# LSTM recurrent products in two-part fp32r form, and vector work divided anew between VectorE and GpSimd

### What does this kernel compute?

```python
def _lstm_last(Wih, Whh, bih, bhh, xs):
    def step(carry, x_t):
        h, c = carry
        g = x_t @ Wih.T + h @ Whh.T + bias
        i, f, gg, o = jnp.split(g, 4, axis=-1)
        c = sigmoid(f) * c + sigmoid(i) * tanh(gg)
        h = sigmoid(o) * tanh(c)
        return ((h, c), None)
...
for p in range(1, MAX_SKIP + 1):                  # windows of 1, 2, 3, 4 tokens
    nw = T // p
    last = _lstm_last(Wih[p-1], Whh[p-1], bih[p-1], bhh[p-1], windows_of_p(h))
    h = h.at[:, arange(nw) * p + p - 1, :].set(last)
...
x2 = _layernorm(x1 + o, g2, be2)
m = gelu(x2 @ W1 + b1) @ W2 + b2
y = _layernorm(x2 + m, g3, be3)
x = _layernorm(x + y)
```

### Which lines change?

The recurrent weights of window lengths 2 to 4 (`U_high`, `U_low`) and the hidden state (`state_high`, `state_low`) are split into fp32r high and low parts, and each gate's recurrent product becomes three fp32r products: the low part of the state comes in last. VectorE makes all low parts and most high ones; `hidden_high` computes the product of gate and tanh a second time, rounded to fp32r, ahead of `hidden`. ScalarE makes two of the high parts of the state and two of the weights. At the end, four of the eight `m_gain3` and three of the four `t_x2` move from VectorE to GpSimd, `m_skip:2` moves the other way, and some copies and relus change between ScalarE and VectorE. The lists of all four engines are in a new order. The long lists are cut here to all of GpSimd's and eight lines of VectorE's around the last cells.

```diff
+def engine_of(word):
+    return [word in order.split() for order in (TENSOR, SCALAR, VECTOR, GPSIMD)].index(True)
+
+
+def after_switch(eng, sem, name, n, count=None):
+
+    if n > 0 and engine_of(f"{name}:{n}") != engine_of(f"{name}:{n - 1}"):
+        eng.wait_ge(sem, n if count is None else count)
...
 GPSIMD = """
     constants:0 causal:0 root:0 split_rows:0 rstd:0 rstd:1 rstd:2 rstd:3 rstd:4 rstd:5 rstd:6 rstd:7 t_rstd0:0
-    t_rstd0:1 t_rstd1:0 t_rstd1:1 t_rstd0:2 t_spread_inv:0 m_skip:0 m_skip:1 m_skip:2 t_rstd1:2 t_rstd0:3 t_rstd2:0
-    t_rstd1:3 t_spread_inv:1 t_spread_inv:2 m_skip:3 m_skip:4 m_skip:5 t_rstd2:1 m_skip:6 t_spread_inv:3 m_skip:7
-    t_rstd2:2 t_rstd2:3 m_rstd3:0 m_rstd3:1 m_rstd3:2 m_rstd3:3 m_rstd4:0 m_rstd3:4 m_rstd3:5 m_rstd4:1 m_rstd4:2
-    m_rstd3:6 m_rstd3:7 m_rstd4:3 m_rstd4:4 m_rstd4:5 m_rstd4:6 m_rstd4:7
+    t_rstd1:0 t_rstd0:1 m_skip:0 t_rstd0:2 m_skip:1 t_rstd1:1 t_spread_inv:0 m_skip:3 t_rstd0:3 t_rstd1:2 t_rstd2:0
+    t_rstd1:3 t_spread_inv:1 t_x2:0 m_skip:4 m_skip:5 t_rstd2:1 t_spread_inv:2 t_x2:1 m_skip:6 m_skip:7 t_spread_inv:3
+    t_rstd2:2 t_rstd2:3 m_rstd3:0 m_rstd3:1 m_gain3:0 t_x2:3 m_rstd3:2 m_rstd3:3 m_rstd4:0 m_gain3:2 m_gain3:3
+    m_rstd3:4 m_rstd3:5 m_rstd4:1 m_rstd4:2 m_rstd4:3 m_rstd3:6 m_rstd3:7 m_gain3:6 m_rstd4:4 m_rstd4:5 m_rstd4:6
+    m_rstd4:7
 """
 
...
+    hidden:14 hidden_low:14 fresh_part:9 hidden_high:9 fresh_kept:16 split_low:18 hidden:9 kept_part:16 hidden_low:9
+    hidden:16 hidden_high:16 hidden_low:16 split_low:13 fresh_kept:11 split_low:20 kept_part:11 hidden:11
+    fresh_kept:18 hidden_high:11 hidden_low:11 kept_part:18 hidden_high:18 hidden:18 hidden_low:18 fresh_kept:13
+    kept_part:13 hidden:13 copy_first:15 fresh_kept:20 kept_part:20 split_low:17 hidden:20 split_high:19 fresh_part:15
+    t_res0:0 hidden:15 hidden_high:15 hidden_low:15 t_stats0:0 t_moments0:0 split_low:19 fresh_kept:17 t_norm0:0
+    t_res0:1 kept_part:17 split_low:21 hidden_high:17 hidden:17 hidden_low:17 t_stats1:0 t_moments1:0 t_scale:0
+    fresh_kept:19 kept_part:19 t_shift:0 hidden_high:19 hidden:19 hidden_low:19 t_skip:0 t_stats0:1 t_moments0:1
+    fresh_kept:21 kept_part:21 hidden:21 t_norm0:1 t_res0:2 t_stats0:2 t_max:0 t_max:1 t_max:2 t_moments0:2 t_stats1:1
...
         W_high=sb("W_high", [P, SKIPS, GATES, P], F32R), W_low=sb("W_low", [P, SKIPS, GATES, P], F32R),
+        U_high=sb("U_high", [P, SKIPS - 1, GATES, P], F32R), U_low=sb("U_low", [P, SKIPS - 1, GATES, P], F32R),
...
+        token_low=[sb(f"token_low{n}", wide, F32R) for n in range(2)], state=sb("state", wide),
+        state_high=sb("state_high", wide, F32R), state_low=sb("state_low", wide, F32R))
...
+    def state_high(q):
+        if q > 1:
+            after_switch(dve, s["lw"]["state_high"], "high_U", q, q - 1)
+        dve.wait_ge(s["lstm_loaded"][1], 16)
+        nc.vector.tensor_copy(t["U_high"][:, q - 1], t["raw"][:, 1, q * GATES:(q + 1) * GATES, :]).then_inc(s["lw"]["state_high"], 1)
+
+    def state_low(q):
+        dve.wait_ge(s["lstm_loaded"][1], 16)
+        dve.wait_ge(s["lw"]["state_high"], q)
+        nc.vector.tensor_tensor(t["U_low"][:, q - 1], t["raw"][:, 1, q * GATES:(q + 1) * GATES, :], t["U_high"][:, q - 1],
+                                ALU.subtract).then_inc(s["lw"]["state_low"], 1)
+    return dict(low_W=low, high_W=high, high_U=state_high, low_U=state_low)
...
     def state_products(c):
         k, b = cell(c)
-        q = CELLS[k][0] - 1
-        pe.wait_ge(s["hidden"][b], k)
+        p, step = CELLS[k][0], kept_before(k + 1)
+        high, low = (view(L[n], k, b) for n in ("state_high", "state_low"))
         if b == 0:
-            pe.wait_ge(load["lstm_loaded"][1], 16)
-        for g in gates_of(k):
-            nc.tensor.matmul(bank(t, k, b, g), t["raw"][:, 1, q * GATES + g, :], view(L["state"], k, b), start=False, stop=True) \
+            pe.wait_ge(load["lw"]["state_low"], p - 1)
+        pe.wait_ge(s["state_split"][b], 2 * step - 1)
+
+        def high_products(g):
+            nc.tensor.matmul(bank(t, k, b, g), t["U_high"][:, p - 2, g, :], high, start=False, stop=False)
+            nc.tensor.matmul(bank(t, k, b, g), t["U_low"][:, p - 2, g, :], high, start=False, stop=False)
+
+        def low_product(g):
+            nc.tensor.matmul(bank(t, k, b, g), t["U_high"][:, p - 2, g, :], low, start=False, stop=True) \
                 .then_inc(s["gate_done"][b], 1)
+        *early, last = gates_of(k)
+        for g in early:
+            high_products(g)
+        pe.wait_ge(s["state_split"][b], 2 * step)
+        for g in early:
+            low_product(g)
+        high_products(last)
+        low_product(last)
     return dict(token_products=token_products, fill_products=fill_products, state_products=state_products)
 
 
...
+    def hidden_high(c):
+        k, b = cell(c)
+        act.wait_ge(s["hidden"][b], k + 1)
+        nc.scalar.activation(view(L["state_high"], k, b), view(L["state"], k, b), ACT.Copy).then_inc(s["state_split"][b], 1)
...
+    def hidden_high(c):
+
+        k, b = cell(c)
+        dve.wait_ge(s["tanh"][b], k + 1)
+        dve.wait_ge(s["gate_ready"][b], gates_before(k + 1))
+        vec.tensor_tensor(view(L["state_high"], k, b), view(L["gate"][O], k, b), view(L["gate"][I], k, b), ALU.mult) \
+            .then_inc(s["state_split"][b], 1)
+
+    def hidden_low(c):
+
+        k, b = cell(c)
+        dve.wait_ge(s["state_split"][b], 2 * kept_before(k + 2) - 1)
+        dve.wait_ge(s["hidden"][b], k + 1)
+        vec.tensor_tensor(view(L["state_low"], k, b), view(L["state"], k, b), view(L["state_high"], k, b), ALU.subtract) \
+            .then_inc(s["state_split"][b], 1)
+
...
+    def copy_m1(g):
+        after_switch(dve, g_["m1_copied"], "copy_m1", g)
+        dve.wait_ge(g_["m1_done"], g + 1)
+        after(dve, g_["h1_done"], g - 1)
+        nc.vector.tensor_copy(t["gcn"]["m1"][g % 2][:, :, :], t["psum"][B_M1[g]][:, :, :]).then_inc(g_["m1_copied"], 1)
+
+    def relu_2(g):
+        after_switch(dve, g_["h2_ready"], "relu_2", g)
+        dve.wait_ge(g_["h2_done"], g + 1)
+        nc.vector.tensor_scalar(group(t["H"], g), t["psum"][B_H2[g]][:, :, :], 0.0, None, ALU.max).then_inc(g_["h2_ready"], 1)
+    return dict(relu_1=relu_1, copy_m2=copy_m2, copy_m1=copy_m1, relu_2=relu_2)
...
+    def copy_pT(n):
+        g, h = divmod(n, HEADS)
+        after_switch(dve, s["pT_copied"], "t_copy_pT", n)
+        after(dve, s["mix_done"], g)
+        copy(B_PT[h], T["probT"][:, h], s["p_turned"], n + 1, s["pT_copied"])
...
+    def gain_2(g):
+        pool.wait_ge(s["norms"][2]["normed"], g + 1)
+        for j in range(GROUP // PART):
+            nc.gpsimd.tensor_tensor(half(t["x2"], g * GROUP // PART + j), half(T["res2"], j), over(t["rep"][:, 2, :], PART), ALU.mult) \
+                .then_inc(s["x2_ready"], 1)
+
...
+    def skip(i):
+        after_switch(dve, s["skip_ready"], "m_skip", i)
+        dve.wait_ge(tr_norm["normed"], i * PART // GROUP + 1)
+        nc.vector.tensor_tensor(M["skip"][i], half(t["X"], i), over(t["rep"][:, 5, :], PART), ALU.add) \
+            .then_inc(s["skip_ready"], 1)
...
+    def gain_3(i):
+        b = i % RING
+        after_switch(pool, s["gained"], "m_gain3", i)
+        pool.wait_ge(s["norms"][0]["normed"], i + 1)
+        nc.gpsimd.tensor_tensor(M["part"][:, b], M["part"][:, b], over(t["rep"][:, 4, :], PART), ALU.mult).then_inc(s["gained"], 1)
+
+    def residual_4(i):
+        b = i % RING
+        after_switch(pool, s["res4_ready"], "m_res4", i)
+        pool.wait_ge(s["gained"], i + 1)
+        pool.wait_ge(s["skip_ready"], i + 1)
+        after(pool, s["normed_a"], i - RING + 1)
+        nc.gpsimd.tensor_tensor(M["res4"][:, b], M["part"][:, b], M["skip"][i], ALU.add).then_inc(s["res4_ready"], 1)
+
...
```

More of the change, by code:

```diff
@@ new lines @@
+    mix:6 squaring:16 turn_probs:7 spread_1:0 sum_diagonal:17 mix:7 project_1:0 spread_1:1 squaring:17 spread_2:0
+    project_1:1 project_2:0 squaring:18 spread_2:1 spread_1:2 squaring:19 project_2:1 token_products:0 sum_diagonal:20
+    spread_1:3 squaring:20 project_1:2 token_products:2 project_1:3 spread_2:2 squaring:21 spread_2:3 project_2:2
+    squaring:22 token_products:4 sum_diagonal:23 project_2:3 squaring:23 token_products:6 state_products:6 squaring:24
+    token_products:1 squaring:25 rayleigh_product:0 token_products:3 token_products:8 rayleigh_sums:0
@@ new lines @@
+    t_project:3 t_mask:9 t_turn_probs:4 t_values:2 t_fill:8 t_mask:8 t_turn_probs:5 t_turn_probs:6 t_turn_probs:7
+    t_mask:11 t_mask:10 t_scores:2 t_turn_inv:1 t_mix:1 t_turn_x1:3 t_out:1 t_keys:3 t_queries:3 t_values:3
+    t_turn_probs:8 t_turn_probs:9 t_mask:13 t_mask:14 t_turn_probs:10 t_mask:15 t_mask:12 t_scores:3 t_turn_probs:11
+    m_turn:0 t_turn_inv:2 t_mix:2 m_turn:1 t_turn_probs:12 t_out:2 t_turn_probs:13 m_fill:0 t_turn_probs:14 m_up:0
+    t_turn_probs:15 m_turn:2 t_turn_inv:3 t_mix:3 m_turn:3 m_up:1 t_out:3 m_down:0 m_down:1 m_turn:4 m_up:2 m_up:3
@@ L125 @@
[L125 to L134, removed]
```

(86 more changed lines are left out.)

102 lines of the change are left out of this document (35 added, 67 removed).

### What does the profiler show before the change?

The page is one execution under the profiler, slowest core; times in us unless marked ns, Lnnn a source line. Parts: engine busy times, 40 slices in busy tenths (PEclk is TensorE's granted clock), DMA queues, the critical chain, the costliest instruction groups (busy, mean ns, idle before and its releaser), DMA issues.

```text
span 232.1 us, 4738 instructions; the slowest of 8 cores (231.1 to 232.1 us)
## 1 busy us (share of the span) xinstructions
PE 210.1 (91%) x1462; PEld 164.7 (71%) x1467; DVE 181.3 (78%) x640; ACT 164.0 (71%) x451; POOL 49.7 (21%) x81
## 2 busy tenths in 40 slices
PE   7799999999999999999999998996999998999900
PEld 3588988999885677665788786573868776798700
DVE  0479988997776577776556889979898896999994
ACT  1367798776977478858757745458569998949882
POOL 3085111113000000000000023003611215313763
PEclk9999999999999999999999999999999999999975
DMA  6999000000000000000000000000000000000023
GB/s 137 241 311 312 16 1 3 0 6 0 0 3 0 0 1 1 3 0 0 0 3 0 0 0 4 0 1 0 3 0 4 3 1 0 3 0 1 3 68 113
DMA packets 5321, 7.20 MB, mean 31 GB/s; under 512 B 1201, under 2 KB 3761, under 8 KB 5042
## 3 DMA queue, kind: packets, MB, share of 16 engines
q1 hardware_dynamic: 5008, 6.76, 10.2%
q10 hardware_dynamic: 290, 0.15, 0.3%
HBM read 5.85 MB, written 1.05 MB: 30 GB/s over the span
## 4 chain that ended last, share of the span: by engine, by line
PE 67%; DVE 13%; ACT 10%; issue 4%; DMA 4%; POOL 1%; ACTq 0%; DVEq 0%; POOLq 0%
PE bank L1119 8%; PE bank L1072 4%; PE bank L1094 4%; ACT raw L1378 4%; PE bank L1074 4%; PE bank L1073 4%; ACT gate L1136 3%; PE bank L686 3%; PE bank L722 3%; PE bank L552 3%; DMA adjs<-in_adjs_dram 3%; PE bank L1332 2%; DVE mlp_st L304 2%; PE bank L1313 2%; PE bank L433 2%
## 5 line engine op out<-in xcount | busy, mean ns | idle before, releaser
L1136 ACT ACTIVATE gate<-bank,cols 128x256 f32<-128x256 f32 (+2 forms) x78 | 41.1, 563 | 14.0 <-PE bank L1119 11.7
L1578 POOL TENSOR_TENSOR tr_rstd<-tr_mv,half 128x4 f32<-128x4 f32 x12 | 12.4, 1042 | 111.4 <-DVE tr_mv L312 111.4
L1119 PE MATMUL bank<-state,raw 128*128 128x256 f32 (+2 forms) x96 | 28.3, 438 | 0.1
L1072 PE MATMUL bank<-token_high,W_high 128*128 128x256 f32 (+2 forms) x60 | 22.1, 369 | 0.9 <-ACT gate L1136 0.9
L1378 ACT ACTIVATE raw<-bank,tr_top 128x128 f32<-128x128 f32 x64 | 22.5, 398 | 0.2 <-DVE tr_top L1478 0.2
L1119 PEld LDWEIGHTS bank<-state,raw 128*128 128x128 f32 x96 | 17.6, 190 | 6.6 <-issue 2.9
L1074 PE MATMUL bank<-token_low,W_high 128*128 128x256 f32 (+2 forms) x60 | 19.7, 328 | 0.0
L1073 PE MATMUL bank<-token_high,W_low 128*128 128x256 f32 (+2 forms) x60 | 19.7, 328 | 0.0
L1150 ACT ACTIVATE gate<-cell 128x512 f32<-128x512 f32 (+2 forms) x22 | 11.2, 512 | 8.4 <-DVE cell L1182 4.8
L1378 ACT ACTIVATION_READ_ACCUMULATOR raw<-bank,tr_top 128x1 f32 x64 | 15.2, 238 | 0.0
L869 POOL TENSOR_TENSOR rstd<-mv,half 128x4 f32<-128x4 f32 x8 | 8.1, 1009 | 30.4 <-DVE mv L312 22.1
(11 more groups left out here) (237 smaller groups left out, 564.2 us busy)
## 6 DMA issues: line engine op xcount, KB each, us to landing
raw<-in_lstm_dram SPq DMA_DIRECT2D x2, 1024.0 KB, 12.2
x<-in_xT_dram SPq DMA_DIRECT2D x4, 256.0 KB, 5.9
X<-in_x_dram SPq DMA_DIRECT2D x4, 256.0 KB, 7.7
out_dram<-x SPq DMA_DIRECT2D x8, 128.0 KB, 1.8
Wlate<-in_late_dram SPq DMA_DIRECT2D x1, 704.0 KB, 13.5
rep<-in_affine_dram SPq DMA_DIRECT2D x1, 384.0 KB, 13.4
Wfuse<-in_fuse_dram SPq DMA_DIRECT2D x2, 128.0 KB, 3.3
bg<-bpart SPq DMA_DIRECT2D x9, 0.5 KB, 1.7
```

The source lines that it names most:

```text
L1072: nc.tensor.matmul(bank(t, k, b, g), t["W_high"][:, q, g, :], high, start=True, stop=False)
L1119: nc.tensor.matmul(bank(t, k, b, g), t["raw"][:, 1, q * GATES + g, :], view(L["state"], k, b), start=False, stop=True) \
L1136: nc.scalar.activation(view(L["gate"][g], k, b), bank(t, k, b, g), ACT.Tanh if g == G else ACT.Sigmoid, bias=t["cols"][:, q * GATES + g:q ...
L1578: nc.gpsimd.tensor_tensor(rs[:, :], mv[:, 0, :, 1], t["half"][:, :], ALU.pow).then_inc(s["norms"][n]["rstd_ready"], 1)
```

### How fast was the old version?

| | |
|---|---|
| time, median of 3 (lowest to highest) | 233.73 us (233.41 to 235.54) |
| the profiled execution: time, span of its slowest core | 234.12 us, 232.1 us |
| TensorE busy (matmuls) | 210.1 us, 91% of the span |
| TensorE weight loads | 164.7 us, 71% |
| VectorE busy | 181.3 us, 78% |
| ScalarE busy | 164.0 us, 71% |
| GpSimd busy | 49.7 us, 21% |
| chain that ended last | PE 67%, DVE 13%, ACT 10%, issue 4%, DMA 4%, POOL 1% |

### What was predicted before the run?

The prediction took TensorE to set the pace in the LSTM stage and VectorE to be the path at the end. It summed 233.7 - 4.7 + 2.5 - 0.6 = 230.9, likeliest 231.0 us, range 228.5 to 234.2.

### Faster or slower?

The kernel now needs 1.0% less time.

The changed kernel takes 231.51 us (median of 20; 230.89 us the lowest) where the one before takes 233.78 (median of 20): the ratio is 0.9896, with an interval of 0.9878 to 0.9914. It is faster by about 1%, and the interval lies on both sides of that mark. The spans of the profiled executions are 229.6 and 232.1 us. The forecast was 231.0 us.

A forecast was written before the change was run, and what follows sets the result against it.

The forecast's parts named there:

- TensorE's price: LSTM stage: three fp32r products cost 0.69, 0.46 and 0.36 us at 512, 336 and 256 columns, saving 4.7 us of TensorE.
- VectorE's load: LSTM stage: high parts, low parts and the weights' low parts add some 14 us, taking VectorE to about nine tenths busy.
- What the split is worth: LSTM recurrent products: 4.7 us saved, 2.5 given back because waiting for the low part lengthens the last cells by some 0.5 us.
- The end: End of the kernel, VectorE the path: four gains and an x2 or two leave it, 0.6 counted of about 2.4 us.
- The way to a slower kernel: LSTM stage: VectorE, loaded with splits, becomes the path, twelve cells lose 0.5 us each, 235.2 us; slower by over 1%: 0.15.

### Why was the prediction right in its number, and where its steps were wrong?

The kernel became 1.04% faster (231.51 us, ratio 0.9896 with 0.9878 to 0.9914), against a forecast of 231.0 us. The sum was near by luck: its terms were not, and their errors cancelled. **The main cause of the 2.3 us is the exchange of small vector work from VectorE to GpSimd at the end of the program, in an order in which VectorE doesn't wait for it.** With the exchange alone undone the kernel took 235.01 us (ratio 1.0039), 3.5 us more. With the split of the LSTM's recurrent products alone undone it took 231.76 us (ratio 0.9889, 0.9841 to 0.9937), the same as with it within half a per cent.

The stages show which part acts where. The lengths are in us, medians of the eight cores of each profiled execution; the cores agree within 0.1 us in nearly all of the middle columns (within 0.4 with the old orders and the exchange) and within 0.7 in the last, while the start of the first gates varies by up to 1.2 us between them. "Last cells" is from the first half's last cell to the last cell of the LSTM.

| kernel | to the first gates | to the first half's last cell | last cells | to the last scores | to the end |
|---|---|---|---|---|---|
| before | 61.2 | 67.3 | 17.7 | 45.2 | 40.4 |
| changed | 59.8 | 66.0 | 20.0 | 44.4 | 38.5 |
| changed, recurrent products in fp32 | 59.5 | 67.9 | 18.7 | 44.7 | 37.8 |
| changed, only the last three cells in fp32 | 60.0 | 66.0 | 18.7 | 44.7 | 37.7 |
| changed, without the exchange | 59.6 | 66.0 | 20.0 | 45.6 | 40.6 |
| changed, without split and exchange | 59.8 | 67.9 | 18.7 | 45.8 | 40.6 |
| old orders with the exchange, fp32 | 61.1 | 67.3 | 17.7 | 45.2 | 44.3 |

**TensorE's price: right.** Forecast was that three fp32r products (a high and a low part of each factor, rounded to the fp32r type) cost 0.69, 0.46 and 0.36 us where one fp32 product costs 0.86, 0.57 and 0.43, 4.7 us for all 48 gates. The chain after shows 0.68, 0.46 and 0.36 for three. TensorE's busy time as a whole is 3.1 us lower with the split than with fp32 products (205.9 against 209.0).

**VectorE's load: size off, 14 us forecast, 11.1 measured** (191.7 us busy against 180.6 with fp32 products). The low part of the state was priced by the low part of the tokens, 0.61 us. At 256 columns it took 0.43, at 336 0.50 where a token's took 0.62; at 512 both took 0.69. At 256 and 336 the tokens lie with a stride of four and three and the state does not, which fits, though no run tests it apart.

**What the split is worth: mis-sized.** The forecast gave back 2.5 of the 4.7 us and kept 2.2. The kernel kept nothing that can be measured; without the exchange the split was worth 0.9 us by the medians (235.01 against 235.91 us). Of the nearly 4 us that it saves on TensorE in the cells up to the first half's last one, 1.9 shortened the path; whether the rest is lost to VectorE's added work or to other waits was not tested apart. The last three cells of the second half gave back 1.3, 0.4 us a cell (forecast: 0.5), by the mechanism forecast: no gate is complete before the low part. After the high part of the state the last cell's first gate started 1.40 us later, where it had started 0.86 us after the fp32 state. With the exchange in place the end is 0.8 us longer with the split than without it (38.5 against 37.8), and the forecast had no term for that; VectorE then has 0.6 us more to do after the last scores (33.2 us against 32.6), so it seems to carry its delay along, which is a reading and not shown. With only these three cells put back to fp32 the kernel took 230.14 us (ratio 0.9822, 0.9769 to 0.9875), 1.4 us less than the changed kernel: that part of the split costs more than it brings.

**The end: the step that failed.** Of the VectorE work that leaves the end the forecast counted 2.4 us, and let 0.6 of it through, since GpSimd is slower and already makes the rstd that the path waits for. In fact 3.8 us left VectorE from the transformer's middle on (three `t_x2`, of two instructions each, moved, and one `m_skip` came back), and undoing it cost 3.5 us by the medians, nearly all (3.2 by the stages: 1.1 ahead of the last scores and 2.1 behind). The four gains alone back on VectorE (1.7 us of work) cost 1.4 us. VectorE is the path there, and what leaves it is gained nearly one for one.

**The orders: the term that was missing.** The forecast took the new orders as neutral. They are not: without exchange and split, but with some copies and relus moved between ScalarE and VectorE, the kernel took 235.91 us (ratio 1.0066, 1.0035 to 1.0097), slower than with the old ones. The stages show two sides of it: every kernel with the new lists reaches the first gates of the LSTM 1.1 to 1.7 us earlier, and the new lists without the exchange lose about 2.5 us from there on, 1.0 of it in the last cell, where the traces show a step of the transformer's norm (1.1 us on VectorE) ahead of the update of the cell's state and no longer behind it. What in the lists makes the start earlier was not tried apart. But in the old orders the exchange itself cost 3.9 us (238.03 us, ratio 1.0170) where in the new ones it gains. The forecast's reason to discount, that GpSimd comes late, is true of the old order: VectorE waited there 2.8 us for the gains, 1.5 for the rstd and 1.3 for x2. The new order puts other work between a gain on GpSimd and the residual that needs it (seven instructions between `m_norm3:0` and `m_res4:0`), and the trace after shows no such wait. So the exchange and the orders can't be priced apart; each alone is a loss, together they are the gain.

**The way to a slower kernel** was named as the split making VectorE the path of every cell, 0.5 us each, 235.2 us. The last three cells of the second half lost 0.4 us each to the split; up to the first half's last cell it was a gain.

### What carries over to other kernels?

Work moved off a full engine is worth nearly its full duration (3.5 of 3.8 us here) if the full engine has something else to do until the result comes, and it is a loss if its reader stands only a few places on (3.9 us here, with two to five): look at what lies between the moved instruction and its first reader before you price the move. A cheaper product that needs an operand in two parts should be priced by when its last part is there; use it where other work fills the wait, and keep the plain form in the cells where the recurrence meets the next stage. When a change has several parts, a sum that comes out right says nothing on its terms: undo the parts one at a time.

### What did the runs show of the hardware?

- In the kernel with the exchange in the old orders, one added wait left TensorE idle for 1.86 us at about 58 us. In the next five microseconds it was busy throughout, and on six of the eight cores the granted clock averaged 0.66 of full speed; on the slowest core it was 0.50 from 61 to 64 us, the lower of its two levels (1.2 and 2.4 GHz). With the wait taken out the clock stayed at 1.00 there and the kernel took 238.03 us in place of 241.33: 3.3 us for a gap of 1.9. On the other two cores the same gap left the clock at 1.00; core 0 then took 236.5 us with the gap and 235.2 without. The Trainium skill (TensorE: Matmul & The Clock Gate, Part 1) says of the gate that "the default state is throttled, and activity releases the throttle"; by that rule a gap can cost more than its own length, and the traces of the six cores agree. The kernel before has 10.00 us of matmuls in the same ten microseconds.
- Three fp32r products of 256 columns take 0.36 us in the chain, 0.12 each, though the profile shows 0.19 us for a weight load; loads and products overlap.
